# ffn weights narrowed from DRAM to DRAM during the mlp stage, and loaded as bf16 at its end

**Profile.** One profiled execution on the slowest core, in us unless ns is written; L12 is line 12 of the kernel. 1 busy time (PEld: TensorE's weight loads), 2 busy tenths in 40 slices (PEclk: granted clock), 3 DMA queues, 4 the chain that ended last, 5 costly groups with the idle time before them and its releaser, 6 DMA issues. The chain is left out here.

```text
span 2900.3 us, 38272 instructions
## 1 busy us (share of the span) xinstructions
PE 2435.4 (84%) x14016; PEld 1561.6 (54%) x14016; DVE 1472.5 (51%) x2749; ACT 1142.2 (39%) x1867; POOL 1125.0 (39%) x735
## 2 busy tenths in 40 slices
PE   5999958888879999846676599999999983599997
PEld 4666636555544444413454477777777761245553
DVE  1555543333435555448777302444444447377775
ACT  1222215444314444414656402323233232567772
POOL 7646300000028787845354101122121224565651
PEclk9999988999969999967776699999999996799998
DMA  5334233121221111033433460222221229545444
GB/s 203 119 142 145 87 108 137 62 94 58 71 85 39 61 53 41 34 121 102 146 118 128 132 220 1 89 72 87 73 87 59 87 87 225 123 97 124 115 96 115
DMA packets 109924, 293.08 MB, mean 101 GB/s; under 512 B 13985, under 2 KB 63649, under 8 KB 86862
## 3 DMA queue, kind: packets, MB, share of 16 engines
q1 hardware_dynamic: 97582, 245.98, 23.7%
q0 software_dynamic: 12192, 45.09, 7.9%
HBM read 219.38 MB, written 92.64 MB: 108 GB/s over the span
## 5 line engine op out<-in xcount | busy, mean ns | idle before, releaser
L1727 POOL TENSOR_TENSOR e_drive<-e_od,e_coef 128x1536 f32<-128x1536 f32 x16 | 68.5, 4278 | 639.7 <-DVE e_coef L1708 639.7
L2413 DVE TENSOR_TENSOR ef_xs<-e_up_ps,e_silu 128x256 f32<-128x256 f32 x128 | 53.1, 424 | 445.7 <-issue 161.5
L2302 PE MATMUL e_out_ps<-ef_wd_xb,ef_xs 128*128 128x512 f32 x512 | 265.8, 601 | 2.5 <-DVE ef_xs L2413 2.5
L2288 PE MATMUL e_gate_ps<-ef_inv,ef_wg 128*128 128x256 f32 x1024 | 246.3, 384 | 20.3 <-DMA ef_wu<-in_mlp_up 14.8
L2296 PE MATMUL e_up_ps<-ef_inv,ef_wu 128*128 128x256 f32 x1024 | 242.3, 380 | 0.0
L1495 ACT ACTIVATE c_p<-c_s_ps 128x1024 f32<-128x1024 f32 (+1 forms) x160 | 150.2, 939 | 225.9 <-PE c_s_ps L1446 224.0
L2288 PEld LDWEIGHTS e_gate_ps<-ef_inv,ef_wg 128*128 128x128 f32 x1024 | 187.0, 191 | 52.9 <-issue 25.7
L2296 PEld LDWEIGHTS e_up_ps<-ef_inv,ef_wu 128*128 128x128 f32 x1024 | 195.0, 190 | 26.7
L1382 POOL TENSOR_TENSOR c_total<-c_total,c_p 128x1024 f32<-128x1024 f32 x96 | 200.1, 2084 | 12.8 <-ACT c_p L1495 3.8
L376 PE MATMUL a_fw<-a_xt,a_dft 128*128 128x256 f32 x768 | 172.0, 385 | 12.3 <-ACT a_sq L447 11.6
L2365 ACT ACTIVATE e_silu<-e_gate_ps 128x256 f32<-128x256 f32 x128 | 46.3, 383 | 342.4 <-PE e_gate_ps L2288 342.1
(11 more groups left out here) (262 smaller groups left out, 5151.3 us busy)
## 6 DMA issues: line engine op xcount, KB each, us to landing
a_xf<-in_x_twice SPq DMA_DIRECT2D x16, 1024.0 KB, 6.0
a_xl<-in_x_twice SPq DMA_DIRECT2D x16, 1024.0 KB, 8.0
h<-a_xn SPq DMA_DIRECT2D x16, 1024.0 KB, 10.5
b_x<-h SPq DMA_DIRECT2D x16, 1024.0 KB, 7.1
d_hs<-h SPq DMA_DIRECT2D x16, 1024.0 KB, 6.5
hs<-d_hs SPq DMA_DIRECT2D x16, 1024.0 KB, 7.4
e_hs<-hs SPq DMA_DIRECT2D x16, 1024.0 KB, 4.9
e_res<-h SPq DMA_DIRECT2D x16, 1024.0 KB, 4.8
```

The source lines that it names most:

```text
L1727: self.nc.gpsimd.tensor_tensor(out, od, coef, ALU.mult).then_inc(self.drive_ready, 1)
L2288: last = nc.tensor.matmul(gate_ps[n % 2][:, 0:N], wg[:, c, m * P:(m + 1) * P], y[:, g % 2, c, :], start=(c == 0), stop=(c == HC - 1))
L2302: nc.tensor.matmul(out_ps[t % GT][:], lhs, wo[:, m, 0:H], start=(m == 0), stop=(m == MC - 1))
```

**Starting point.**

| what | value |
|---|---|
| time, median of 3 runs (lowest to highest) | 2899.96 us (2899.65 to 2905.58) |
| profiled execution, own time | 2902.07 us |
| its span in the trace | 2900.3 us |
| busy share PE, DVE, ACT, POOL | 84%, 51%, 39%, 39% |
| mlp pass, slices 25 to 32 of 40 (1740 to 2320 us): PE and DMA busy | PE 9 or more tenths; DMA 0 to 2 tenths |
| end of mlp, start of ffn, slice 34 (2393 to 2465 us): PE, PE clock, DMA | PE 3 tenths; clock 6 tenths; DMA 9 tenths |

**Task.**

```python
# end of the second layer (mlp part)
gate = jnp.einsum('bli,oi->blo', g_in, mlp_in_w[0])
up = jnp.einsum('bli,oi->blo', u_in, mlp_in_w[1])
hidden_states = rat_write(hidden_states, jax.nn.silu(gate) * up, ...)
x = _layernorm(x + hidden_states)                    # h2 in the kernel

# third layer: ffn; the weights hold whole numbers from -127 to 127, as f32
def _dynamic_quant(x, inv_smooth):
    xs = x.astype(jnp.float32) * inv_smooth
    scale = jnp.maximum(jnp.max(jnp.abs(xs), axis=-1, keepdims=True) / QMAX, 1e-08)
    q = jnp.clip(jnp.round(xs / scale), -QMAX, QMAX)
    return (q, scale)
x_flat = x.reshape(-1, H).astype(jnp.bfloat16)
qg, sg = _dynamic_quant(x_flat, inv_gate)
qu, su = _dynamic_quant(x_flat, inv_up)
inter = jax.nn.silu(_quant_gemm(qg, sg, w_gate, s_wgate)) * _quant_gemm(qu, su, w_up, s_wup)
inter = jnp.clip(inter, -SWIGLU_LIMIT, SWIGLU_LIMIT).astype(jnp.bfloat16)
qi, si = _dynamic_quant(inter, inv_inter)
x = _layernorm(x + _quant_gemm(qi, si, w_down, s_wdown))
```

**Change tried.** The three ffn weights get bf16 copies in DRAM. GpSimd issues one DRAM-to-DRAM transfer each, f32 to bf16, ahead of tiles 2, 5 and 8 of the mlp pass, and the loads at its end read these copies. The first two ffn row tiles (xb) now lie in the second half of the memory of y, and the second smoothing vector in the place that xb had behind the down weights. So the loads of xb are issued as soon as the last up product is done, ahead of gate and up weights, and the second smoothing vector after the last output product. The ffn pass is changed in the names of its buffers only.

```diff
-        self.wd_xb = sb("wd_xb", [P, FF // P + 2, D], BF16)
-        self.inv = sb("inv", [P, 2, D], F32)
+        self.wd_inv = sb("wd_inv", [P, FF // P + 2, D], BF16)
+        self.inv_xb = sb("inv_xb", [P, 2, D], F32)
+        self.inv = [self.inv_xb[:, 0, :], self.wd_inv[:, FF // P:, :].rearrange("p k d -> p (k d)").bitcast(F32)]
+        self.xb = self.inv_xb[:, 1, :].bitcast(BF16).rearrange("p (t d) -> p t d", t=2)
...
                 if t == TILES - 2:
-                    for i in range(2):
-                        sp.wait_ge(up_ready, SLOTS)
-                        sp.dma_start(nxt.inv[:, i, :], ffn_inv[i]).then_inc(nxt.inv_in[i], 16)
+                    sp.wait_ge(up_ready, SLOTS)
+                    sp.dma_start(nxt.inv[0], ffn_inv[0]).then_inc(nxt.inv_in[0], 16)
+                    sp.wait_ge(last_out, 2)
+                    sp.dma_start(nxt.inv[1], ffn_inv[1]).then_inc(nxt.inv_in[1], 16)
                 store_tile(t)
...
             for t in range(TILES - GT):
+                if t in (2, 5, 8):
+                    i = t // 3
+                    nc.gpsimd.dma_start(narrow[i], ffn_w[i]).then_inc(narrow_out, 16)
                 drive(t)
+            pool.wait_ge(up_ready, SLOTS)
+            for t in range(2):
+                pool.wait_ge(h2_out[t], 16)
+                nc.gpsimd.dma_start(nxt.xb[:, t, :], h2[t * P:(t + 1) * P, :]).then_inc(nxt.xb_in[t], 16)
             pool.wait_ge(gate_ready, SLOTS)
-            nc.gpsimd.dma_start(nxt.w_in_up[0][:], ffn_w[0].rearrange("(c p) f -> p c f", p=P)) \
+            pool.wait_ge(narrow_out, 48)
+            nc.gpsimd.dma_start(nxt.w_in_up[0][:], narrow[0].rearrange("(c p) f -> p c f", p=P)) \
                 .then_inc(nxt.w_in[0], 16)
-            pool.wait_ge(up_ready, SLOTS)
-            nc.gpsimd.dma_start(nxt.w_in_up[1][:], ffn_w[1].rearrange("(c p) f -> p c f", p=P)) \
+            nc.gpsimd.dma_start(nxt.w_in_up[1][:], narrow[1].rearrange("(c p) f -> p c f", p=P)) \
                 .then_inc(nxt.w_in[1], 16)
             drive(TILES - 2)
             pool.wait_ge(last_out, 2)
-            for t in range(2):
-                pool.wait_ge(h2_out[t], 16)
-                nc.gpsimd.dma_start(nxt.wd_xb[:, FF // P + t, :], h2[t * P:(t + 1) * P, :]).then_inc(nxt.xb_in[t], 16)
-            nc.gpsimd.dma_start(nxt.wd_xb[:, 0:FF // P, :], ffn_w[2].rearrange("(c p) d -> p c d", p=P)) \
+            nc.gpsimd.dma_start(nxt.wd_inv[:, 0:FF // P, :], narrow[2].rearrange("(c p) d -> p c d", p=P)) \
                 .then_inc(nxt.w_in[2], 16)
             drive(TILES - 1)
             for i in range(2):
                 pool.wait_ge(nxt.xb_in[0], 16)
                 pool.wait_ge(nxt.inv_in[i], 16)
-                nc.gpsimd.tensor_tensor(nxt.xs[:, i, :], nxt.wd_xb[:, FF // P, :], nxt.inv[:, i, :], ALU.mult) \
+                nc.gpsimd.tensor_tensor(nxt.xs[:, i, :], nxt.xb[:, 0, :], nxt.inv[i], ALU.mult) \
                     .then_inc(nxt.xs_ready, 1)
...
+    narrow = [dram("ffn_gate_b", (D, FF), BF16), dram("ffn_up_b", (D, FF), BF16), dram("ffn_down_b", (FF, D), BF16)]
```

More of the change, by code:

```diff
@@ L2129, in mlp_views, with pass_mlp @@
                   for w in self.w_in_up)
-        wo = self.wd_xb[:].rearrange("p k d -> p (k d)").bitcast(F32)[:, 0:M // P * OD]
-        y = self.inv[:].rearrange("p i d -> p (i d)").rearrange("p (i c t) -> p i c t", i=2, c=2 * HC)
+        wo = self.wd_inv[:].rearrange("p k d -> p (k d)").bitcast(F32)[:, 0:M // P * OD]
+        y = self.inv_xb[:].rearrange("p i d -> p (i d)").rearrange("p (i c t) -> p i c t", i=2, c=2 * HC)
         mt = self.xs[:].rearrange("p i d -> p (i d)").rearrange("p (m t) -> p m t", m=M // P)
         return wg, wu, wo.rearrange("p (m o) -> p m o", o=OD), y, mt
-def pass_mlp(nc, sem, y2_t, w_gate, w_up, w_out, du, du_bias, ab_bias, hs1, h1, h2, nxt, ffn_w, ffn_inv):
+def pass_mlp(nc, sem, y2_t, w_gate, w_up, w_out, du, du_bias, ab_bias, hs1, h1, h2, nxt, ffn_w, ffn_inv, narrow):
     GT = 2
@@ L2178, in pass_mlp @@
         silu_ready, mt_ready = sem("e_silu_ready"), sem("e_mt_ready")
-        mt_used, last_out = sem("e_mt_used"), sem("e_last_out")
+        mt_used, last_out, narrow_out = sem("e_mt_used"), sem("e_last_out"), sem("e_narrow_out")
         hs_in = [sem(f"e_hs_in{i}") for i in range(2)]
@@ L2517, in pass_ffn @@
         ident = sb("ident", [P, P], BF16)
-        w_in_up, wd, inv, xs = begun.w_in_up, begun.wd_xb[:, 0:KF, :], begun.inv, begun.xs
+        w_in_up, wd, inv, xs = begun.w_in_up, begun.wd_inv[:, 0:KF, :], begun.inv, begun.xs
         inv_i = sb("inv_i", [P, FF])
@@ L2521, in pass_ffn @@
         ws_d = sb("ws_d", [P, D])
-        xb = begun.wd_xb[:, KF:KF + 2, :]
+        xb = begun.xb
         q = sb("q", [P, 2, D], BF16)
@@ L2609, in smooth @@
                     wait(pool, q_ready, 2 * t - 1 + i)
-                    nc.gpsimd.tensor_tensor(xs[:, i, :], xb[:, t % 2, :], inv[:, i, :], ALU.mult).then_inc(xs_ready, 1)
+                    nc.gpsimd.tensor_tensor(xs[:, i, :], xb[:, t % 2, :], inv[i], ALU.mult).then_inc(xs_ready, 1)
             def weigh_gate(t):
@@ L2908, in build @@
                  ins["mlp_du_bias"], ins["mlp_ab_bias"], hs1, h1, h2, ffn_start,
-                 (ins["ffn_gate"], ins["ffn_up"], ins["ffn_down"]), (ins["ffn_inv_gate"], ins["ffn_inv_up"]))
+                 (ins["ffn_gate"], ins["ffn_up"], ins["ffn_down"]), (ins["ffn_inv_gate"], ins["ffn_inv_up"]), narrow)
         nc.all_engine_barrier()
```

**Effect.** The edit hardly moved the run time (-0.36%).

| | before | after |
|---|---|---|
| time, median of 8 runs each | 2900.98 us | 2891.65 us (2888.37 to 2894.66) |
| ratio, 95% interval | | 0.9964 (0.9953 to 0.9975) |
| span of the profiled execution | 2900.3 us | 2891.7 us |
| start of mlp pass to start of ffn pass | 836.3 us | 826.6 us |
| start of ffn pass to the end | 413.3 us | 412.0 us |

The kernel is faster by about 9 us, 0.36%, where 15 us were forecast. The last two lines count from GpSimd's first instruction of one pass, the fill of its identity matrix, to that of the next. The mlp pass lost 9.7 us and the ffn pass 1.3; the unchanged passes ahead took 2.4 us more in this one execution (1653.1 against 1650.7 us).

A forecast was written before the change was run, and what follows sets the result against it. The prediction took the mlp-ffn border, passed at 2487.0 us, as held by the down weights' cast load; afterwards the last store alone would set it, 2467.2 + 4 + 0.8 = 2472, so 15 us off: 2885.5 us, range 2881 to 2892.

The forecast's parts named there:

- The border was held by the down weights: Border between mlp and ffn: GpSimd's drain, to 2486.4 us, was held by the down weights' cast load, landing at 2486.2.
- The rate of the loads: End of mlp pass: narrowing loads write 213 GB/s, plain copies about 425; three loads take about 30 us, not 59.
- The price of the narrowing in the middle: Middle of mlp pass: three bursts of some 20 us slow loads issued well ahead; cost nothing or 1 us.
- The slower end that was named as the main risk: Bursts delay y and state loads; TensorE stalls some 8 us at each, 24 against 15 gained, about 2909 us; slower 0.04.
- The ffn pass only shifts: After the border: the ffn stage only shifts, with no gain or loss of its own.
- The last store: End of mlp: store to h2 issued at 2467.2 us takes about 4 instead of 8.6; border then waits for it alone.
- holds nothing up: End of mlp: scaling of first ffn rows follows GpSimd's last tile at 2455 us, ends near 2463.5 and delays nothing.

**Why the prediction was right in direction and short in size.**

The forecast was 2885.5 us, within 2881 to 2892, and all 15 us were to come off the border between the two blocks. The direction and its cause came out, and about two thirds of the 15. That the measured 2891.65 us still lies in the range, 0.35 us from its end, is luck: no term and no rival of the forecast held the 6 us that were lost.

**The border was held by the down weights: right.** Before, GpSimd's drain, the instruction that ends its part of a block, lasted until 2486.4 us and the down weights landed at 2486.2; SyncE had been ready at 2476.2. The main cause of the gain is that the weights now land at 2454.8 us, 20.6 us after their issue, and no longer hold the border. With the same new buffers but the weights loaded from f32, they landed 51.3 us after their issue, GpSimd's drain ended 0.3 us behind them, and the kernel took 2899.86 us, the time of before (ratio 1.0). With the narrowing alone, and no buffer moved, it took 2889.49 us, all of the gain (ratio 0.9964, as with the whole change).

**The rate of the loads: nearly right.** The forecast took 425 GB/s for bf16 copies against 213 for the narrowing loads, and the down weights at 2450 us. The copies were read at about 400 and the down weights landed at 2454.8 us, well before the last store, so the difference cost nothing.

**The price of the narrowing in the middle: right, nothing.** The three transfers took 23 to 24 us each. From the first state load of the mlp pass that waits for a finished tile to the last, 591.08 us passed before (1812.10 to 2403.18) and 591.03 after (1814.08 to 2405.11). The slower end that was named as the main risk, TensorE waiting for delayed loads, did not come.

**The ffn pass only shifts: nearly right.** It took 413.3 us before and 412.0 after, 411.6 to 412.6 in all five profiles with narrowed weights and 413.1 with the f32 loads in the new buffers. What these 1 to 2 us come from is not shown.

**The last store: its length right, its start wrong.** About 4 us were forecast, 3.8 measured. But its issue was to be done at 2467.2 us, and was done at 2475.4. Of these 8.2 us, 1.8 are the later start of the end stretch in this execution (VectorE's last state step began at 2458.65 us instead of 2456.85). The other 6.4 are the failed step.

**The step that failed: "holds nothing up".** The forecast let GpSimd multiply the first ffn rows as soon as its last tile was done, looked only at when it would end, and kept VectorE's instructions at their old lengths. But VectorE's last state step took 5.52 us instead of 1.76, and its residual add 5.95 instead of 2.29, 7.4 us more on the path to the last store; the normalisation, which the multiplications had stretched before, gave back 1.0 (2.36 to 1.34 us). With the multiplications made to wait for the add, the two took 1.76 and 2.29 us again and the mlp pass 821.0 and 820.4 us, 15 to 16 less than the 836.3 of before: the 15 that were forecast. The changed kernel's two profiles have 826.6 and 827.4. The path is not quite the forecast's there: GpSimd came last, 0.6 us behind SyncE. The size in time is less certain: that kernel took 2890.12 us in five runs, and in six more 2885.62 against 2891.29 for the changed kernel beside it, with intervals that overlap.

The timeline shows how they disturb each other: the two engines take turns. GpSimd's first multiplication, begun at 2456.97 us during a VectorE product, lasted 5.59 us instead of 4.09; VectorE's state step, begun at 2458.65 during that multiplication, ended 1.6 us after it, about its own length of 1.76; the second multiplication and the add repeat this. The statistics, which read one tensor, took 2.47 us with and without a multiplication beside them. Arriving weights were not the cause: the DMA engines were idle from 2457.5 us on, and before the change, with these engines full, the two VectorE instructions took 1.76 and 2.29 us. The normalisation reads one tensor too and was stretched beside a multiplication, so one input alone does not keep an instruction clear. The Trainium skill, in "SBUF — State Buffer", section "Who interferes with whom", has the rule that a VectorE instruction with two inputs in SBUF and a GpSimd instruction that reads SBUF contend for one port, while a VectorE instruction with one input and no two-port mode does not; this trace agrees, with 5.52 us against 1.76 for two inputs, and the statistics, with one, fit it with 2.47 us in either case.

**What the profile before showed of this cost.** Not this pair: GpSimd waited 6.48 us for the first rows there, which it had issued behind the gate and up weights, and began at 2461.68 us, 0.65 us after the add had ended. The slow loads had kept the two apart. Quicker loads end this, with or without moving the rows: with the narrowing alone the two instructions took 5.52 and 5.95 us as well. But the same state step, 1.75 us long in the middle of the pass, could be seen to suffer from another GpSimd instruction in that profile, an addition into the state:

```profile
2396.19 2.93 POOL L1740 TENSOR_TENSOR e_hs<-e_hs,e_skip 128x512 f32<-128x512 f32 x1
2397.76 2.97 DVE L1770 TENSOR_TENSOR e_hs<-e_hs,e_drive 128x1536 f32<-128x1536 f32 x1
```

Begun during that addition, it ended 1.6 us after it, as it later did beside the multiplication. So the cost could have been put into the forecast from the profile before.

**What to carry to other kernels.**

When a wait is removed, ask of the engine that it held back not only when it will now be done, but beside what it will now run: here GpSimd products of some 4.1 us, begun ahead of VectorE instructions with two SBUF tensors, cost these 3.8 and 3.7 us. If VectorE is on the path, let GpSimd wait for the last such instruction, even if GpSimd then ends later. In the kernel before, the border also waited for a load whose data nobody needed yet: the first product with the down weights began at 2536.4 us, 49 us behind it. Bytes of such loads are worth moving to where the DMA engines are free.

**What the runs showed of the hardware that was not expected.**

GpSimd's drain at the end of a block ended with the landing of the loads it had issued, though no instruction of the block waits for them: in the kernel before 2486.4 us against a landing at 2486.2, and 2483.9 against 2483.6 with the new buffers and f32 weights. With the weights landed at 2454.8 us it ended at 2468.8, 0.7 us behind GpSimd's last multiplication.

Unchanged code scatters by more than the change's missing part: over the seven profiles the start of the mlp pass lay between 1646.3 and 1653.1 us, while the length of that pass was 826.6, 827.2 and 827.4 us in the three profiles with narrowed weights and the slow instructions, and 821.0 and 820.4 in the two with narrowed weights and without them. Here the length of the stretch that was changed told two kernels apart where five timed runs did not.
